# Beta as the bias of the decay exponential, and the query triangle masked on GpSimd, in a gated delta rule kernel

### What is the reference?

```python
q = q * rsqrt(sum(q * q) + EPS)         # per head of 64, after convolution, SiLU and rotation
k = k * rsqrt(sum(k * k) + EPS)
beta = sigmoid(x @ bw + bb)
alpha = exp(-exp(A_log) * softplus(x @ gkw + gkb + dt_bias))
def step(S, (qt, kt, vt, at, bt)):
    ot = qt @ S + D * sum(qt * kt) * vt
    S = at * (S - bt * kt (kt @ S)) + bt * kt vt
    return S, ot
o = g * silu(rms_norm(o) * onorm_w)
x = x + (o @ Wo) * silu(ffn(x))
```

### Which lines change?

Beta enters the decay as exp(x + ln beta), one activation per head with ln beta as its bias, and the keys scaled by beta, their transposes and their copy are gone. `AT` is written unmasked, one column shifted, and GpSimd multiplies it with the triangle after the loop over tiles. The squares have a tile of their own, with a column of epsilon that the sum takes in.

```diff
-    sq, osq = m1, m12
+    sq = sb("sq", [P, 2 * GH, DH + 1])
+    osq = m12
...
+        def mask_products(i, s):
+            par = s % 2
+            for c in range(NT):
+                pool.wait_ge(at_rdy, 1 + val(i, 2 * NT, 2 * (c + 1)))
+                pool.sem_inc(passed, 1)
+                tt(AT[:, par, c, :, :], AT[:, par, c, :, :], mshift[:, :].rearrange("p (o t) -> p o t", o=1).to_broadcast([P, GH, P]),
+                   ALU.mult).then_inc(mk_rdy, 1)
...
             if now:
                 gate_heads(now[0], now[1])
+            if made:
+                mask_products(made[0], made[1])
+            if now:
                 gate_heads_end(now[0], now[1])
...
             act.wait_ge(kl_rdy, 1 + nb * NG * NT)
+            act.wait_ge(gstep, 1 + nb * 4 + 2)
+            A(lnb[:, :, :], coef[:, BETA, :, :], ACT.Ln).then_inc(lnb_rdy, 1)
...
-            act.wait_ge(em_rdy, 1 + n(0))
-            A(flat(ex).rearrange("p h t -> p (h t)"), ps[:, 6, :], ACT.Exp).then_inc(ex_rdy, 1)
+            act.wait_ge(at_rdy, 1 + 2 * n(0))
+            act.wait_ge(lnb_rdy, 1 + bt + 1)
+            for h in range(GH):
+                A(ex[:, h, :], ps[:, 6, h * P:(h + 1) * P], ACT.Exp,
+                  bias=lnb[:, c, s * GH + h:s * GH + h + 1]).then_inc(ex_rdy, 1)
...
-            A(flat(kbT).rearrange("p a t -> p (a t)"), ps[:, 4, 0:GW], ACT.Copy).then_inc(kbT_rdy, 1)
...
-            V.tensor_scalar(eb[:, :, :], eb[:, :, :], 1.0, None, ALU.add).then_inc(gstep, 1)
+            V.tensor_scalar(eb[:, :, :], eb[:, :, :], 1.0, BETA_CEIL, ALU.add, ALU.min).then_inc(gstep, 1)
...
-            V.tensor_reduce(ss[:, :], hd(sq[:, :], 2 * GH), AX.X, ALU.add).then_inc(ss_mid, 1)
-            dve.wait_ge(ss_mid, 1 + n())
-            V.tensor_scalar(ss[:, :], ss[:, :], RMS_EPS, None, ALU.add).then_inc(ss_rdy, 1)
+            V.tensor_reduce(ss[:, :], flat(sq), AX.X, ALU.add).then_inc(ss_rdy, 1)
...
-            for k, name in ((0, BETA), (1, G_INCL)):
-                V.tensor_tensor(hd(kbg[:, k, :]), hd(qk[:, c % 2, 1, :]), heads(coef[:, name, c, s * GH:(s + 1) * GH]),
-                                ALU.mult).then_inc(kbg_rdy, 1)
+            V.tensor_tensor(hd(kbg[:, 1, :]), hd(qk[:, c % 2, 1, :]), heads(coef[:, G_INCL, c, s * GH:(s + 1) * GH]),
+                            ALU.mult).then_inc(kbg_rdy, 1)
...
-        def mask_decay(i, s, bt, c):
-            V.tensor_tensor(em[:, :, 1:], ex[:, :, 0:P - 1], mshift[:, 1:].rearrange("p (o t) -> p o t", o=1).to_broadcast([P, GH, P - 1]),
-                            ALU.mult).then_inc(em_rdy, 1)
...
-            V.tensor_tensor(pick(AT[:, par, c, :, :]), banks[:, :, :, 1, :], pick(em[:, :, :]), ALU.mult).then_inc(at_rdy, 2)
+            V.tensor_tensor(pick(AT[:, par, c, :, :])[:, :, :, 1:], banks[:, :, :, 1, 1:], pick(ex[:, :, :])[:, :, :, 0:P - 1],
+                            ALU.mult).then_inc(at_rdy, 2)
...
-            for k in range(2):
-                for t in range(GP):
-                    last = tr(ps[:, 4, k * GW + t * P:k * GW + (t + 1) * P], kbg[:, k, t * P:(t + 1) * P], ident[:, :])
+            for t in range(GP):
+                last = tr(ps[:, 4, GW + t * P:GW + (t + 1) * P], kbg[:, 1, t * P:(t + 1) * P], ident[:, :])
...
-            pe.wait_ge(kbT_rdy, 1 + n())
-            pe.wait_ge(ex_rdy, 1 + n())
+            pe.wait_ge(ex_rdy, 1 + GH * n())
...
-                    last = mm(ps[:, 6 + j, a * 2 * P:(a + 1) * 2 * P], kbT[r, a, :],
+                    last = mm(ps[:, 6 + j, a * 2 * P:(a + 1) * 2 * P], kqT[r, a, 0, :],
                               kqT[r, a, :, :].rearrange("p k t -> p (k t)"), start=True, stop=True)
...
-                pe.wait_ge(at_rdy, 1 + val(i, 2 * NT, 2 * NT))
+                pe.wait_ge(mk_rdy, 1 + val(i, NT, NT))
```

More of the change, by code:

```diff
@@ L788 @@
 LOG_FLOOR = -200.0
+BETA_CEIL = 5e37
 def delta_phase(nc, ctx, io, scratch, out):
@@ L850, in delta_phase @@
     kqT = sb("kqT", [P, GP, 2, P])
-    kbT = sb("kbT", [P, GP, P])
+    lnb = sb("lnb", [P, NT, H])
     lm = sb("lm", [P, GH, P])
     ex = sb("ex", [P, GH, P])
-    em = sb("em", [P, GH, P])
     LT = sb("LT", [P, 2, NT, GH, P])
@@ L932, in delta_phase @@
     sq_rdy = sem("sq_rdy")
-    ss_mid = sem("ss_mid")
     ss_rdy = sem("ss_rdy")
@@ L945, in delta_phase @@
     ex_rdy = sem("ex_rdy")
-    em_rdy = sem("em_rdy")
+    mk_rdy = sem("mk_rdy")
     kq_ps = sem("kq_ps")
@@ L949, in delta_phase @@
     kb_ps = sem("kb_ps")
-    kbT_rdy = sem("kbT_rdy")
+    lnb_rdy = sem("lnb_rdy")
     kgT_rdy = sem("kgT_rdy")
@@ L1133, in _ @@
         tt = nc.gpsimd.tensor_tensor
-        nc.gpsimd.memset(em[:, :, 0:1], 0.0).then_inc(init1, 1)
+        nc.gpsimd.memset(AT[:, :, :, :, 0:1].rearrange("p k c h o -> p (k c h) o"), 0.0).then_inc(init1, 1)
         nc.gpsimd.memset(flat(T16), 0.0).then_inc(init1, 1)
@@ L1139, in _ @@
         nc.gpsimd.memset(flat(mhalf), -0.5).then_inc(init1, 1)
-        pool.wait_ge(init1, 1 + 5)
+        nc.gpsimd.memset(sq[:, :, DH:], RMS_EPS).then_inc(init1, 1)
+        pool.wait_ge(init1, 1 + 6)
         pool.wait_ge(loaded, 1 + LOADED)
@@ L1326, in squares @@
             act.wait_ge(qk_rdy, 1 + n())
-            A(sq[:, :], qk[:, c % 2, :, :].rearrange("p a n -> p (a n)"), ACT.Square).then_inc(sq_rdy, 1)
+            A(sq[:, :, 0:DH], qk[:, c % 2, :, :].rearrange("p a (h d) -> p (a h) d", d=DH), ACT.Square).then_inc(sq_rdy, 1)
         def decay_exp(i, s, bt, c):
@@ L1463, in turn @@
             tail(conv, mid, now)
-        act.wait_ge(init1, 1 + 5)
+        act.wait_ge(init1, 1 + 6)
         for step in range(-3, 1):
@@ L1549, in scale_keys @@
             dve.wait_ge(kb_ps, 1 + n(0))
-            for k, name in ((0, BETA), (1, G_INCL)):
-                V.tensor_tensor(hd(kbg[:, k, :]), hd(qk[:, c % 2, 1, :]), heads(coef[:, name, c, s * GH:(s + 1) * GH]),
-                                ALU.mult).then_inc(kbg_rdy, 1)
-        def mask_decay(i, s, bt, c):
-            n = lambda k=1, m=1: i * NT * m + c * m + k
-            dve.wait_ge(ex_rdy, 1 + n())
-            dve.wait_ge(at_rdy, 1 + 2 * n(0))
-            V.tensor_tensor(em[:, :, 1:], ex[:, :, 0:P - 1], mshift[:, 1:].rearrange("p (o t) -> p o t", o=1).to_broadcast([P, GH, P - 1]),
-                            ALU.mult).then_inc(em_rdy, 1)
+            V.tensor_tensor(hd(kbg[:, 1, :]), hd(qk[:, c % 2, 1, :]), heads(coef[:, G_INCL, c, s * GH:(s + 1) * GH]),
+                            ALU.mult).then_inc(kbg_rdy, 1)
         def products(i, s, bt, c):
@@ L1566, in products @@
             dve.wait_ge(kk_ps, 1 + n())
-            dve.wait_ge(em_rdy, 1 + n())
+            dve.wait_ge(ex_rdy, 1 + GH * n())
             banks = ps[:, 6:8, :].rearrange("p j (a k t) -> p j a k t", a=GP, k=2)
@@ L1725, in tiles @@
                     scale_keys(*made, c)
-                    mask_decay(*made, c)
                     if c + 1 < NT:
@@ L1788, in turn @@
             tail(conv, made, mid, now)
-        dve.wait_ge(init1, 1 + 5)
+        dve.wait_ge(init1, 1 + 6)
         for step in range(-3, 1):
@@ L1904, in keys_T @@
             last.then_inc(kq_ps, 1)
-            pe.wait_ge(kbg_rdy, 1 + 2 * n())
+            pe.wait_ge(kbg_rdy, 1 + n())
             if c == 0:
@@ L2157, in turn @@
             tail(conv_g, mid, now)
-        pe.wait_ge(init1, 1 + 5)
+        pe.wait_ge(init1, 1 + 6)
         for step in range(-3, 1):
```

### What did one profiled run look like?

How to read it: one execution, slowest core, us unless ns; L and a number is a source line. 1 busy time by engine, 2 the same in 40 slices (tenths; PEclk the granted TensorE clock), 3 DMA queues, 4 the chain that set the end, 5 groups by cost and what they waited for, 6 DMA issues and landing times.

```text
span 4177.5 us, 88915 instructions
## 1 busy us (share of the span) xinstructions
PE 3670.4 (88%) x31336; PEld 2385.0 (57%) x31336; DVE 2875.0 (69%) x6250; ACT 1865.4 (45%) x3972; POOL 1585.7 (38%) x1422
## 2 busy tenths in 40 slices
PE   5999999999999999947888888888898888888976
PEld 3555555555555555525665656665666666656665
DVE  3565666665656566648887787887877878878751
ACT  2444444443444444434554554554545545545431
POOL 2111111111111111125565655565656656656542
PEclk9999999999999999968999999999999999999976
DMA  2000000000000000021111111111112121111110
GB/s 108 1 16 1 17 1 16 1 16 1 16 1 14 3 1 16 1 81 28 26 36 28 39 35 40 21 35 39 33 21 49 26 49 21 33 42 33 21 41 6
DMA packets 299139, 105.72 MB, mean 25 GB/s; under 512 B 273264, under 2 KB 286832, under 8 KB 297840
## 3 DMA queue, kind: packets, MB, share of 16 engines
q1 hardware_dynamic: 298624, 99.24, 10.1%
HBM read 73.78 MB, written 25.95 MB: 24 GB/s over the span
## 4 chain that ended last, share of the span: by engine, by line
PE 27%; DVE 14%; issue 6%; ACT 4%; DMA 2%; POOL 2%; SPq 1%; DVEq 0%; POOLq 0%; ACTq 0%
DVE d_acc L1522 5%; PE d_ps L2052 3%; PE d_ps L1858 3%; PE d_ps L1932 3%; PE d_ps L2037 3%; PE d_ps L2071 3%; PE d_ps L1894 2%; PE d_ps L1911 1%; PE d_ps L1903 1%; DMA blocks_scratch<-d_LT 1%; DVE d_AT L1571 1%; DVE d_pw L1625 1%; PE d_ps L1873 1%; DMA d_LB<-blocks_scratch 1%; POOL d_qk L1159 1%
## 5 line engine op out<-in xcount | busy, mean ns | idle before, releaser
L231 POOL TENSOR_TENSOR f_qk<-f_m 128x512 f32<-128x512 f32 x128 | 162.3, 1273 | 1393.2 <-DVE f_m L416 1393.2
L1522 DVE SCALAR_TENSOR_TENSOR d_acc<-d_ps,d_cw,d_acc 128x511 f32<-128x511 f32 (+2 forms) x576 | 423.9, 743 | 51.7 <-ACT d_acc L1292 38.1
L1858 PE MATMUL d_ps<-d_xnT,d_wqkv 128*128 128x512 f32 x768 | 415.1, 668 | 10.0 <-DVE d_acc L1522 10.0
L316 ACT ACTIVATE f_pr<-f_sm,f_nb,f_qsc 128x256 f32<-128x256 f32 (+1 forms) x512 | 289.2, 566 | 160.9 <-DVE f_nb L453 159.0
L715 PE MATMUL f_ps<-f_m,f_w 128*128 128x512 f32 (+1 forms) x768 | 338.0, 594 | 14.5 <-DVE f_m L497 14.5
L447 DVE CUSTOM_DVE_ANT_0 f_sm<-f_ps,f_mask 128x256 f32<-128x256 f32 (+1 forms) x512 | 179.8, 387 | 135.0 <-PE f_ps L621 129.1
L1164 POOL TENSOR_TENSOR d_rn<-d_ss,d_mhalf 128x8 f32<-128x8 f32 x128 | 220.9, 1726 | 132.5 <-DVE d_ss L1543 130.0
L1159 POOL TENSOR_TENSOR d_qk<-d_m 128x512 f32<-128x512 f32 x128 | 162.1, 1266 | 276.2 <-DVE d_m L1533 268.8
L715 PEld LDWEIGHTS f_ps<-f_m,f_w 128*128 128x128 f32 (+1 forms) x768 | 134.1, 178 | 214.7 <-issue 210.9
L1327 ACT ACTIVATE d_m<-d_qk 128x512 f32<-128x512 f32 x128 | 80.4, 628 | 394.7 <-POOL d_qk L1159 394.7
L646 PE MATMUL f_ps<-f_v,f_pT 128*128 128x64 f32 x1792 | 237.1, 273 | 19.4 <-DVE f_pT L461 19.4
(11 more groups left out here) (211 smaller groups left out, 8775.7 us busy)
## 6 DMA issues: line engine op xcount, KB each, us to landing
d_wqkv<-in_dwqkv SPq DMA_DIRECT2D x33, 768.0 KB, 4.5
blocks_scratch<-d_LT SPq DMA_DIRECT2D x128, 64.0 KB, 2.1
d_T<-inverse_scratch SPq DMA_DIRECT2D x128, 64.0 KB, 2.2
f_xin<-in_x SPq DMA_DIRECT2D x9, 512.0 KB, 4.3
d_xnT<-xnT_scratch SPq DMA_DIRECT2D x9, 512.0 KB, 6.4
xnT_scratch<-f_xT SPq DMA_DIRECT2D x8, 512.0 KB, 3.4
gate_scratch<-f_gate SPq DMA_DIRECT2D x8, 512.0 KB, 2.9
d_xnG<-xnT_scratch SPq DMA_DIRECT2D x8, 512.0 KB, 5.3
```

The source lines that it names most:

```text
L316: nc.scalar.activation(pr[:, u % AHEAD, j, k0:], sm[:, u % AHEAD, j, k0:], ACT.Exp, bias=nb[:, u % AHEAD, j:j + 1], scale=qsc[:, 0, w, h:h ...
L1522: V.scalar_tensor_tensor(out=a[:, k:], in0=ps[:, CV_BANK[n], 0:T - k], scalar=cw[:, X, s * CT + t, TAPS - 1 - k:TAPS - k], in1=a[:, k:], o ...
L1858: last = mm(ps[:, CV_BANK[n], :], wqkv[:, X, k, t * P:(t + 1) * P], xnT[:, k, :], start=k == 0, stop=k == KC - 1)
```

### How long did it take before?

| | before |
|---|---|
| median of 3 runs | 4184.48 us (4175.69 to 4196.33) |
| profiled execution, its time / its span | 4179.32 / 4177.5 us |
| TensorE busy | 3670.4 us (88%) |
| VectorE busy | 2875.0 us (69%) |
| ScalarE busy | 1865.4 us (45%) |
| GpSimd busy | 1585.7 us (38%) |
| 2600 to 2900 us: TensorE, VectorE, ScalarE, GpSimd busy | 263.58, 244.32, 152.26, 182.64 us of 300 |
| granted clock in that stretch | 0.94 |

### What happened to the run time?

The edit cost 2.2% of the run time.

The changed kernel takes 4281.59 us (median of 4, 4263.29 to 4294.3) against 4187.07 us for the kernel before (median of 4); the ratio is 1.0224, with a 95% interval of 1.0169 to 1.0278. It is slower by 2.2%, where 4150 us were forecast. The profiled execution took 4293.97 us, its span is 4292.2 us.

The account below looks back on a forecast made before the run. The prediction took the second part's tiles to be bound by a loop between TensorE and VectorE. Terms of -28, -25, +13 and +13 summed to -27 us, with some further gain from earlier keys: 4150 us, range 4085 to 4195.

Parts of the forecast that it names:

- The mask fits into a 4.4 us wait of GpSimd and is about free: GpSimd, second part: four half products, 4.7 us a group, go into its 4.4 us wait for ScalarE, about free.
- What leaves the loop is 0.22 us of transposes a tile: TensorE-VectorE loop of the tiles: two of four transposes leave for certain, 0.22 us a tile, some 28 us in all.
- Four exponentials take 1.14 us and cost about 0.1 us a tile, 13 us: ScalarE in the tiles: four exponentials of 0.28 us replace one of 0.60; TensorE may wait 0.1 us a tile, 13 us back.
- VectorE was late in the third tile of some groups, up to 25 us: Third tile of some groups: where VectorE was late, up to 0.8 us a group more is gained, 25 us.
- Ln before the gates' exponential costs up to 13 us: ScalarE at the gates: one more table load of 1.28 us and Ln of some 0.3, seven or eight times, up to 13 us.
- The strongest way to the other side was a late copy of the solution, 4230 us: Tiles, ScalarE: each exponential with a bias costs 0.45 us, the solution's copy comes 0.7 us late, 4230 us; slower by over 0.5%: 0.14.
- 200 us off VectorE are mostly beside the loop: VectorE in 128 tiles: a key scaling and the decay masking go, about 200 us busy time, mostly beside the TensorE-VectorE loop.

### Why was the prediction wrong?

The measured outcome, 2.2% slower, has two causes. The multiplications with the triangle on GpSimd, the mask, hold up VectorE in the tails: put alone into the kernel before, they cost 73 us (4262.4 against 4189.4 us). The rest of the change costs as much by itself (4263.4 us without the mask), mainly because TensorE stays at 1.2 GHz in the first tiles of most groups (the four tiles of a turn took 34.24 us in place of 32.06, the tail 38.65 in place of 37.85); with two transposes a tile put back as idle work, and a single exponential that leaves beta out, that cost is gone (4185.4 against 4190.5 us). Together they give 94 us, not the sum: in the profiled executions fewer groups fell into the long low clock with the mask, 11 of 29 in place of 18.

- *The mask fits into a 4.4 us wait of GpSimd and is about free.* This step failed. It is half true of GpSimd: its wait for ScalarE fell from 140.3 to 54.8 us, by 85 us for 159 us of masks. But the four masks a turn then ran beside VectorE's inversion of triangular blocks, whose multiplications waited until the mask then running had ended: products of 16 columns went from 0.18 to 0.91 us, those of 64 columns from 0.27 to 0.99, and the tail of a turn, the stretch behind its four tiles, from 37.85 to 40.47 us. The Trainium skill, "SBUF — State Buffer", section "Who interferes with whom", says that a VectorE instruction with two SBUF inputs contends with a GpSimd instruction that reads SBUF, that one of the two then fully blocks, and that a reduction or an instruction with one SBUF input outside the two-port modes does not. In the block inversion the trace agrees: the reductions kept 0.17 us and the convolution sums, with one input in PSUM, 743 ns, while the multiplications of a turn ended within 0.12 us of GpSimd's ends. Elsewhere it differs, and the measurement decides: a VectorE product of 4 columns with two SBUF inputs ran 87 times in the middle of a GpSimd power of 8 columns and kept its 0.16 us. The same section of the Trainium skill counts copies among the instructions that can enter a two-port mode and then contend; with the mask moved later, beside VectorE's copies, these went from 538 to 949 ns.
- *What leaves the loop is 0.22 us of transposes a tile, and TensorE's clock stays as it was* (the second half was not said, only assumed). The size was right: where the clock is full the two transposes left take 0.22 us in the chain of waits, and with one exponential and no mask the four tiles of groups with little low clock took 30.45 us without the two others and 31.38 with them, 0.93 us for a forecast of 0.88. With the four exponentials these tiles differed by only 0.06 us, so most of that gain was lost. And the clock did not stay. Before, it fell at the start of a group's tiles, behind a pause of 1.6 us for a convolution sum, and was back after 3.4 us; 3.5 us low a turn. After, behind a pause of 1.5 us, it often stayed low through the first tiles, some 16 us, and those groups took 36.2 us; the mean is 8.8 us a turn. Removing 28 us of TensorE work cost more than it gave: with idle transposes put back the kernel without the mask fell from 4263.4 to 4217.8 us. With one exponential the two kernels were the same within the noise (4193.2 without them, 4185.4 with them).
- *Four exponentials take 1.14 us and cost about 0.1 us a tile, 13 us.* The length was right (1.14 us). The cost was mis-sized: with a single exponential, and no mask, the tiles are 0.8 us a group shorter at little low clock, 26 us by that estimate, and with less low clock as well the kernel falls from 4263.4 to 4193.2 us, 70 us. With the idle transposes in place those tiles did not get shorter (31.31 and 31.38 us), and the kernel fell by 32 us, from 4217.8 to 4185.4.
- *VectorE was late in the third tile of some groups, up to 25 us.* In part, as far as the trace shows: TensorE's wait ahead of the decay sums, for VectorE's last decay product, fell from 56.9 to 40.8 us, by 16 us.
- *Ln before the gates' exponential costs up to 13 us.* About right: VectorE's wait for the gates grew from 1.2 to 12.2 us in seven times.
- *The strongest way to the other side was a late copy of the solution, 4230 us.* The side was right, the way only in part: the exponentials were as fast as in the sum (1.14 us for four), and the largest single term, the mask, was not among the dangers.
- *200 us off VectorE are mostly beside the loop.* Right: with the mask left out, a single exponential and the two transposes put back, VectorE's savings stayed and the kernel took 4185.4 against 4190.5 us, the same within the noise. In the changed kernel VectorE lost only 76 us net: 88 us went into the products held up by the mask, and 47 us into two products of the tiles that now often run beside other products of GpSimd.

What stays open: why longer exponentials let the low clock last. In the slow tiles TensorE shows hardly a pause, and no run separated their delay from what follows it. Nor was it isolated what decides which groups are hit: how many are hit differed also between three kernels with tails of the same mean length, 38.7 us (18 of 29 in the kernel without the mask, 10 with the transposes put back, 2 with the single exponential as well).

### What carries over to other kernels?

Before moving an elementwise instruction to GpSimd because it has a wait there, look up in the timeline what VectorE runs in that stretch: here multiplications of two SBUF operands (0.18 to 0.91 us) and copies (0.54 to 0.95 us) stood still behind it, sums with one input from PSUM (0.74 us) and reductions (0.17 us) did not. Work taken off TensorE is not a gain by its busy time where the rows show the clock falling and rising in that stretch; compare the granted clock by stages before and after. An addition that looks free is worth running alone on the old kernel: here the mask alone cost 73 us.

### What was not expected of the hardware?

- One GpSimd instruction of 1.25 us stretched a VectorE product of 16 columns from 0.18 to 1.20 us, and the wait ends with the instruction. The kernel before had such stalls already: in 16 of 30 turns the first step of the block inversion ended with another product of GpSimd.
- Not every GpSimd instruction does this. In the kernel before, VectorE's scaling of the product of q and k, 4 columns from two SBUF operands, ran 87 times in the middle of a GpSimd power of 8 columns that takes 1.75 us, and kept 0.16 us each time.
- Two transposes of 128 columns a tile, whose result nobody reads, shortened the kernel without the mask by 46 us: the time at the low clock in the tiles of a turn fell from 10.6 to 7.2 us.
- The low clock that lasted 3.4 us at the start of a group's tiles before the change often lasted about 16 us with slightly less work there, behind a pause of the same 1.5 us and with no further pause of TensorE above 0.3 us while it lasted in the group looked at; the four tiles then took 36 us in place of 31.
